# Output projection with stationary weights, fold by half rows of the array, and wider query groups in an 8-core vision tower kernel

### What is the reference?

```python
def tok(x, W, b):                      # 64 images, 64 patches of 768 values
    return einsum('bnp,dp->bnd', p, W) + b                     # 768 -> 256

def attn(x, W_qkv, W_out, b_out):      # 16 heads of 64
    q, k, v = split(einsum('bnd,ed->bne', x, W_qkv), 3)
    dots = einsum('bhid,bhjd->bhij', q, k) * d ** (-0.5)
    dots = where(dots >= kth_largest(dots, 6), dots, -max)     # top 10% of 64 keys
    out = einsum('bhij,bhjd->bhid', softmax(dots), relu(v))
    return einsum('bne,de->bnd', out, W_out) + b_out           # 1024 -> 256

def ffn(x, wf, uf, bf, ..., in_c):     # a recurrence over the 64 images
    def step(c, xt):
        ft = sigmoid(xt @ wf.T + c @ uf.T + bf)
        it = sigmoid(xt @ wi.T + c @ ui.T + bi)
        gt = tanh(xt @ wc.T + c @ uc.T + bc)
        return ft * c + it * gt
    c_final = scan(step, in_c, x)
    return tanh(x @ wo.T + c_final @ uo.T + bo)

h = tok(x, ...)
h = h + attn(layernorm(h), ...)
h = h + ffn(layernorm(h), ...)
```

### What does the change do?

Query groups are 4, 4, 8, 8 and 8 pairs instead of eight times 4, each half of a query with a bank of its own, and the evacuation takes all 128 partitions at once. Queries are kept without the zeros that stood in for the other head of a pair; fold multiplies each head (64 rows) on its half of the array's rows, the two heads alternating, each into its own bank. The projection holds the weights stationary and moves the attended rows (64 or 32 columns), so that its output is transposed; ScalarE reads it, a new step `lay` transposes it back with two f32 transposes of 128 rows, and VectorE adds it to the residual. The row groups are 4, 4, 4, 4, 4, 4, 4, 2, 2. The five bias rows come by two loads in the middle of the run, the last one is added by a matmul of 256 columns for each of four tiles. Loads and the orders of all engines are arranged anew; odd query groups keep their folded queries in the weights' staging buffer.

```diff
-QP = 4
-QROWS = QP * 2 * OWN
-ROW_GROUPS = (4, 4, 8, 4, 4, 4, 2, 2)
+Q_GROUPS = (4, 4, 8, 8, 8)
+Q_FIRST = tuple(sum(Q_GROUPS[:q]) for q in range(len(Q_GROUPS)))
+Q_ROWS = tuple(2 * OWN * n for n in Q_GROUPS)
+QROWS = max(Q_ROWS)
+FOLDS = tuple([(k, j, 512 // n) for k in range(2) for j in range(0, 8, 512 // n)] for n in Q_ROWS)
+ROW_GROUPS = (4, 4, 4, 4, 4, 4, 4, 2, 2)
...
+BIASES = GATES + 2 * DIM
+BIAS_CUTS = ((slice(0, DIM), 2 * SW), (slice(DIM, GATES), SW), (slice(GATES, GATES + DIM), SW * SA),
+             (slice(GATES + DIM, BIASES), SW))
...
-EMBEDS, QUERIES, PROJECTS, SPLITS = 3, 2, 4, 3
+EMBEDS, QUERIES, PROJECTS, SPLITS = 3, 2, 2, 3
...
-XB, XS, HB, ZB, SB, PB = 4, 3, 8, 12, 6, 3
+XB, XS, HB, ZB, SB, PB = 4, 3, 8, 16, 5, 3
...
-LOADS = ("x0 tok0 tok1 x1 small x2 v0 v1 x3 q0 q1 x4 k0 own0 k1 x5 own1 x6 own2 out0 out1 x7 own3 ffn0 ffn1 "
-         "x8 own4 rec0 rec1 x9 own5 ") + " ".join(f"x{p} own{p - 4}" for p in range(10, PAIRS)) + " own28 own29 own30 own31"
+LOADS = ("x0 tokb x1 tok0 tok1 v0 x2 x3 v1 x4 q0 q1 own0 x5 k0 k1 own1 own2 out0 x6 x7 out1 own3 own4 x8 ffn0 x9 own5 "
+         "ffn1 rec0 rec1 x10 x11 own6 x12 own7 small x13 x14 x15 x16 x17 x18 own8 own9 x19 x20 x21 own10 x22 x23 own11 "
+         "own12 own13 own14 own15 own16 own17 own18 x24 x25 own19 x26 own20 own21 own22 x27 x28 own23 own24 x29 own25 "
+         "x30 own26 own27 own28 x31 own29 own30 own31")
...
-        "embed:0:0 embed:0:1 embed:0:2 embed:1:0 embed:1:1 embed:1:2 embed:2:0 embed:2:1 embed:2:2 turn:0 embed:3:0 "
...
-        "values:31:1 turn_own:6 start:52 recur:52 attend:30 outx:0 start:53 recur:53 attend:31 outx:1 start:54 recur:54 "
-        "outx:2 project:7:0 start:55 recur:55 project:7:1 gates:7 start:56 recur:56 project:7:2 project:7:3 start:57 "
-        "recur:57 start:58 recur:58 turn_own:7 start:59 recur:59 outx:3 gates:8 start:60 recur:60 start:61 recur:61 "
...
+        "embed:0:0 embed:0:1 embed:0:2 embed:1:0 embed:1:1 embed:1:2 embed:2:0 embed:2:1 embed:2:2 embed:3:0 embed:3:1 "
+        "embed:3:2 turn:0 embed:4:0 embed:4:1 embed:4:2 values:0:0 turn:1 values:0:1 query:0:0 query:0:1 values:1:0 "
...
+        "attend:28 values:31:1 turnp:30 gates:6 start:48 recur:48 attend:29 turnp:31 start:49 recur:49 attend:30 "
+        "project:7:0 start:50 recur:50 project:7:1 attend:31 start:51 lay:7 recur:51 project:8:0 start:52 recur:52 "
+        "project:8:1 turn_own:7 start:53 recur:53 lay:8 start:54 recur:54 start:55 recur:55 turn_own:8 gates:7 start:56 "
+        "recur:56 outx:3 start:57 recur:57 start:58 recur:58 start:59 recur:59 gates:8 start:60 recur:60 start:61 "
...
-        qd = halves("qd", [P, HP, 2, QROWS])
-        qk = halves("qk", [P, 2, KD, 2 * QP, P])
+        qd = halves("qd", [P, HP, QROWS])
+        qk_even = halves("qk", [P, KD, 2 * max(Q_GROUPS), P])
+        qk_odd = [stage[:, n * P * max(Q_GROUPS) * KD // DIM // 4:(n + 1) * P * max(Q_GROUPS) * KD // DIM // 4, :].rearrange(
+            "p s c -> p (s c)").bitcast(F16).rearrange("p (k i r) -> p k i r", k=KD, r=P) for n in range(2)]
+        def qk(q):
+            return qk_odd if q % 2 else qk_even
...
-                for t, b in ((tokb, tok_b), (ffnbo, ffn_bo)):
-                    sp.dma_start(t[:], b.partition_broadcast(P)).then_inc(ld_small, 16)
                 sp.dma_start(c0[:], in_c).then_inc(ld_small, 16)
+                sp.wait_ge(zeroed, 1)
                 for row in (0, LOW_ROW):
-                    sp.dma_start(gateb_f[row:row + 1, 0:GATES], gate_b).then_inc(ld_small, 16)
-                    sp.dma_start(gateb_f[row:row + 1, GATES:GATES + DIM], out_b).then_inc(ld_small, 16)
+                    sp.dma_start(rowb_f[row:row + 1, :], row_b).then_inc(ld_small, 16)
...
+                s, rows = Q_FIRST[q] % ZB, Q_ROWS[q]
                 if n == 0:
...
-                    take("query", q)
-                s = QP * q % ZB
-                for j in range(HP // QUERIES * n, HP // QUERIES * (n + 1)):
+                take("query", q, n)
+                for j in range(HP // QUERIES):
                     for k in range(KD):
-                        last = mm3(wide(("query", q))[:, j * QROWS:(j + 1) * QROWS],
-                                   part(qw, lambda t: t[:, k, j * P:(j + 1) * P]),
-                                   part(zt, lambda t: t[:, k, s:s + QP, :].rearrange(
+                        last = mm3(wide(("query", q, n))[:, j * rows:(j + 1) * rows],
+                                   part(qw, lambda t: t[:, k, (HP // QUERIES * n + j) * P:(HP // QUERIES * n + j + 1) * P]),
+                                   part(zt, lambda t: t[:, k, s:s + Q_GROUPS[q], :].rearrange(
                                        "p s (i t) -> p (s i) t", t=TOKENS)[:, :, 0:OWN]), k == 0, k == KD - 1)
-                if n == QUERIES - 1:
-                    last.then_inc(query_done, 1)
+                last.then_inc(query_done, 1)
             def fold(q, c):
-                pe.wait_ge(query_lo, q + 1)
+                k, first, pairs = FOLDS[q][c]
+                rows = Q_ROWS[q]
+                pe.wait_ge(query_lo, QUERIES * (q + 1))
                 if q == 0:
                     pe.wait_ge(w_lo, weight_count("k1"))
-                take("fold", q, c)
-                k, j0 = c // 2, HP // 2 * (c % 2)
-                for j in range(HP // 2):
-                    last = mm3(wide(("fold", q, c))[:, j * P:(j + 1) * P],
-                               part(kw, lambda t: t[:, j0 + j, k * P:(k + 1) * P]),
-                               part(qd, lambda t: t[:, j0 + j, :, :].rearrange("p h r -> p (h r)")), True, True)
-                last.then_inc(fold_done, 1)
+                for u in range(2):
+                    take("fold", q, c, u)
+                for j in range(pairs):
+                    for n, (w, m) in enumerate(((0, 0), (0, 1), (1, 0))):
+                        for u in range(2):
+                            head = slice(HD * u, HD * u + HD)
+                            last = pe.matmul(wide(("fold", q, c, u))[:, j * rows:(j + 1) * rows],
+                                             kw[w][head, first + j, k * P:(k + 1) * P], qd[m][head, first + j, 0:rows],
+                                             start=n == 0, stop=n == 2)
+                            if n == 2 and j == pairs - 1:
+                                last.then_inc(fold_done, 1)
...
-            def project(r, n):
-                o = wide(("project", r))[own(r), 0:DIM]
-                if n == 0:
+            def project(r, d):
+                n = ROWS[r]
+                if d == 0:
                     pe.wait_ge(att_lo, FIRST_OF[r] + ROW_GROUPS[r])
                     if r == 0:
                         pe.wait_ge(w_lo, weight_count("out1"))
                         pe.wait_ge(bias_ok, 1)
                     take("project", r)
-                    pe.matmul(o, ones[:, 0:ROWS[r]], gateb[:, GATES:GATES + DIM], start=True, stop=False)
-                for j in range(HP // PROJECTS * n, HP // PROJECTS * (n + 1)):
-                    last = mm3(o, part(att, lambda t: t[:, r % 2, j, 0:ROWS[r]]), part(outw, lambda t: t[:, j, :]),
+                o = wide(("project", r))[:, d * P:d * P + n]
+                pe.matmul(o, rowb[:, GATES + d * P:GATES + (d + 1) * P], ones[:, 0:n], start=True, stop=False)
+                for j in range(HP):
+                    last = mm3(o, part(outw, lambda t: t[:, j, d * P:(d + 1) * P]), part(att, lambda t: t[:, r % 2, j, 0:n]),
                                False, j == HP - 1)
-                if n == PROJECTS - 1:
+                if d == KD - 1:
                     last.then_inc(project_done, 1)
+            def lay(r):
+                pe.wait_ge(project_read, r + 1)
+                take("lay", r)
+                for k in range(KD):
+                    last = pe.transpose(p_z[:, k * P:(k + 1) * P], projected[:, k, :], ident[:])
+                last.then_inc(laid, 1)
...
+                o = wide(("outx", n))[:, 0:DIM]
+                pe.matmul(o, ones[:], rowb[:, GATES + DIM:BIASES], start=True, stop=False)
                 for k in range(KD):
-                    last = mm3(wide(("outx", n))[:, 0:DIM], part(z2t, lambda t: t[:, n, k, :]),
-                               part(ffnw, lambda t: t[:, k, GATES:GATES + DIM]), k == 0, k == KD - 1)
+                    last = mm3(o, part(z2t, lambda t: t[:, n, k, :]), part(ffnw, lambda t: t[:, k, GATES:GATES + DIM]),
+                               False, k == KD - 1)
...
+        def folded(q, c, u):
+            return wide(("fold", q, c, u))[:, :].rearrange("p (j i t) -> p j i t", i=2 * Q_GROUPS[q], t=OWN)
+        def fold_place(t, q, c, u):
+            k, first, pairs = FOLDS[q][c]
+            return t[:, k, 0:2 * Q_GROUPS[q], :].rearrange("p i (j u t) -> p j u i t", u=2, t=OWN)[:, first:first + pairs, u, :, :]
+        def queried(q, n):
+            return wide(("query", q, n))[:, 0:HP // QUERIES * Q_ROWS[q]].rearrange("p (j t) -> p j t", t=Q_ROWS[q])
```

(159 more changed lines are left out.)

### Where does the old version spend its time?

One profiled execution on the slowest core, in us unless ns is written; L12 is line 12 of the kernel. 1 busy time (PEld: TensorE's weight loads), 2 busy tenths in 40 slices (PEclk: granted clock), 3 DMA queues, 4 the chain that ended last, 5 costly groups with the idle time before them and its releaser, 6 DMA issues.

```text
span 370.0 us, 15505 instructions; the slowest of 8 cores (366.6 to 370.0 us)
## 1 busy us (share of the span) xinstructions
PE 326.6 (88%) x5376; PEld 253.2 (68%) x5376; DVE 260.5 (70%) x915; ACT 205.2 (55%) x512; POOL 143.6 (39%) x346
## 2 busy tenths in 40 slices
PE   0648898799999999999999999999999999999762
PEld 0425676378897778775688876687867777778651
DVE  3245689998689777968567999757887867664433
ACT  4135779768577556657665777546454555422101
POOL 2244433996444634255642168312132012301001
PEclk9976999899999999999999999999999999999765
DMA  7697652113111111111211011000000000000001
GB/s 178 163 357 217 185 182 89 45 49 90 49 45 49 47 47 48 46 49 46 91 46 47 4 51 46 5 3 5 4 4 3 4 4 4 4 3 4 3 2 58
DMA packets 8739, 21.97 MB, mean 59 GB/s; under 512 B 1492, under 2 KB 2774, under 8 KB 8664
## 3 DMA queue, kind: packets, MB, share of 16 engines
q1 hardware_dynamic: 8664, 20.99, 18.9%
HBM read 19.93 MB, written 0.52 MB: 55 GB/s over the span
## 4 chain that ended last, share of the span: by engine, by line
PE 64%; DVE 11%; issue 9%; ACT 6%; POOL 3%; DMA 3%; SPq 1%; DVEq 1%; POOLq 0%; ACTq 0%
PE p_gates L728 6%; PE p_v L561 5%; PE p_wide L561 5%; PE p_gates L745 5%; PE p_v L563 5%; PE p_v L562 5%; PE p_wide L563 4%; PE p_wide L562 4%; PE p_embed L561 3%; PE p_embed L562 3%; PE p_embed L563 3%; DMA xf<-in_x 3%; PE p_attn L561 3%; PE p_attn L562 2%; PE p_attn L563 2%
## 5 line engine op out<-in xcount | busy, mean ns | idle before, releaser
L491 POOL TENSOR_TENSOR xs_lo<-xf,xs_hi 128x256 f16<-128x256 f32 x96 | 64.5, 694 | 38.2 <-ACT xs_hi L801 38.2
L561 PE MATMUL p_embed<-tokw_hi,xs_hi 128*128 128x256 f16 x168 | 47.3, 282 | 14.6 <-DVE tokw_lo L899 9.2
L818 ACT ACTIVATE vn_hi<-p_v 128x512 f16<-128x512 f32 x64 | 38.2, 596 | 26.0 <-PE p_v L563 24.9
L899 DVE SCALAR_TENSOR_TENSOR vn_lo<-p_v,vn_hi 128x512 f16<-128x512 f32 x64 | 43.8, 686 | 9.3 <-ACT vn_hi L818 8.7
L561 PE MATMUL p_v<-vw_hi,zt_hi 128*128 128x512 f16 x128 | 49.4, 386 | 0.3 <-DVE vn_lo L899 0.3
L562 PE MATMUL p_v<-vw_lo,zt_hi 128*128 128x512 f16 x128 | 49.3, 385 | 0.0
L563 PE MATMUL p_v<-vw_hi,zt_lo 128*128 128x512 f16 x128 | 49.0, 383 | 0.0
L562 PE MATMUL p_embed<-tokw_lo,xs_hi 128*128 128x256 f16 x168 | 47.5, 282 | 0.0
L563 PE MATMUL p_embed<-tokw_hi,xs_lo 128*128 128x256 f16 x168 | 47.4, 282 | 0.0
L728 PEld LDWEIGHTS p_gates<-state_halves,recw_lo 128*128 128x128 f16 x768 | 31.3, 96 | 13.5 <-issue 10.3
L728 PE MATMUL p_gates<-state_halves,recw_lo 128*128 128x8 f16 x768 | 34.2, 167 | 5.1 <-DVE state_halves L1062 5.1
(11 more groups left out here) (151 smaller groups left out, 1081.0 us busy)
## 6 DMA issues: line engine op xcount, KB each, us to landing
xf<-in_x SPq DMA_DIRECT2D x32, 384.0 KB, 3.4
stage<-in_v_w SPq DMA_DIRECT2D x2, 512.0 KB, 12.7
stage<-in_q_w SPq DMA_DIRECT2D x2, 512.0 KB, 10.7
stage<-in_k_w SPq DMA_DIRECT2D x2, 512.0 KB, 11.0
hown<-h SPq DMA_DIRECT2D x64, 8.0 KB
stage<-in_out_w SPq DMA_DIRECT2D x2, 512.0 KB, 9.5
stage<-in_ffn_w SPq DMA_DIRECT2D x2, 512.0 KB, 6.3
stage<-in_rec_w SPq DMA_DIRECT2D x2, 512.0 KB, 4.5
```

Source lines behind the costliest of these rows:

```text
L491: pool.tensor_tensor(xs[1][:, p % XS, cut], xf[:, p % XB, cut], xs[0][:, p % XS, cut], ALU.subtract).then_inc(x_lo, 1)
L561: pe.matmul(o, sh, mh, start=start, stop=False, skip_group_check=skip)
L818: act.activation(vn[0][:, p % VB, 512 * hf:512 * hf + 512], p_v[hf][:, :], ACT.Relu).then_inc(v_hi[hf], 1)
L899: return dve.scalar_tensor_tensor(out=o, in0=src, scalar=scale, in1=hi, op0=op, op1=ALU.subtract)
```

### What were the times without the change?

| | |
|---|---|
| time, median of 3 runs | 371.23 us (370.47 to 371.67) |
| the profiled execution, its own time | 371.6 us |
| its span on the slowest core | 370.0 us (cores 366.6 to 370.0) |
| PE busy | 326.6 us, 88% |
| DVE / ACT / POOL busy | 260.5 / 205.2 / 143.6 us |
| chain that ended last | PE 64%, DVE 11%, issue 9%, ACT 6%, POOL 3%, DMA 3% |
| PE idle before the first embedding | 9.2 us, until the low halves of the embedding weights |
| PE idle at 20 us and at 28.5 us | 4.6 us (low half of the patches), 4.8 us (normalized rows) |
| matmuls of fold / query / projection | 384 of 128 columns / 384 of 64 / 192 of 256 and 8 for the bias |
| f32 transposes `p_turn<-ident,z` | x64, four of them in 0.60 us |

### Faster or slower?

Change in run time: -2.9%.

The changed kernel takes 359.78 us (359.67 to 360.91, 4 runs) against 370.88 us of the kernel before in the same job: ratio 0.9705, 95% interval 0.9679 to 0.9732, so 11.1 us less. The profiled execution's spans are 356.1 to 359.3 us on the eight cores, against 366.6 to 370.0. Single executions in which the cores of a die show a lower clock and take 12 to 25 us longer are left out of all times and ratios.

A forecast was written before the change was run, and what follows sets the result against it. TensorE was taken to bound the kernel until the recurrence does at the end. Sum: 371.2 - 6.3 (projection) - 6 (fold) - 1.5 (start) + 0.5 (output bias matmuls) + 2.5 (end) = 360.4 us; predicted 360.5, from 353 to 368.

The forecast's parts named there:

- The projection: Projection matmuls: 200 of 256 columns cost 22 us; narrower ones about 13 plus 2.7 for transposes, saving 6.3 us.
- The fold: Fold matmuls: two heads at once save 8 us, less about 2 us for changes between half and full rows, leaving 6.
- The step that the two heads run at once: In the fold, both heads run at once on their halves of the array; the 288 matmuls of 128 columns save 8 us.
- the step that the 192 matmuls of 64 columns would save little: In the fold, these matmuls save little from overlap, as two starts cost 0.05 us anyway.
- The two changes of mode: Around the fold, changes between half and full rows take back about 2 us of its saving.
- The start: Start of the kernel: new loads and order may close part of 18.6 us of idle time, saving 1.5 us.
- The end: End: more recurrence steps stand alone, eleven not seven after the last projection, which takes a longer way; 2.5 us lost.
- The rival for a slower kernel: Halves don't overlap, switches cost, groups of 8 pairs make the recurrence run late: about 374 us; slower given 0.05.

### Why was the prediction right?

The time, 359.78 us, came out 0.7 us from the forecast 360.5, and the main reason was the forecast one. Several terms were missed in size, that of the end in part in its mechanism too, and the misses largely cancel.

**The cause of the outcome.** The kernel is 11.1 us faster because TensorE's (PE's) queue of matmuls bounds its middle, and the change takes 15.9 us out of that queue (325.6 to 309.7 us busy, mean of the cores), 11.0 of them ahead of step 44 of the recurrence, which starts 10.6 us earlier. That the queue bounds is shown at steps 28 to 33 of the recurrence by adding to it: 6.0 us of matmuls more there made the kernel 4.8 us slower. For the rest of the stretch from 100 us to step 44 it is read from the trace, where PE is busy 94 to 99% of the time. That most of the gain is two heads of the fold (queries times key weights) running at once on the two halves of the array is shown by taking only the alternation of the heads away: 366.86 us against 359.78 us. By the ratios that is 6.8 of the 11 us; the new projection, 7.2 us less in the queue, and the other terms make up the rest, and behind step 44 about 5 us of the saved work turn into idle time. Smaller query evacuations, the groups of 8 pairs and the bias loads were not tested by themselves.

**The projection: 6.3 us were forecast, 7.2 us measured.** Forecast were 22 us before against 13 and 2.7 for the transposes after. Measured were 23.8 against 13.2 and 3.4. Starts 0.03 us apart for 64 columns instead of 0.11 for 256 held exactly. With the old form put back into the new order the kernel took 376.73 us, 16.5 more by the ratios; 10.5 us of that is queue, as there it also runs for nine row groups instead of eight, 1.8 is other work, some of it at half clock, and 2.9 is idle time, above all PE waiting for a bank that VectorE frees late.

**The fold: 6 us were forecast, 8 us measured.** The step that the two heads run at once, which no row of before showed, was right: the pairs of 128 columns stand 56 ns apart, as the single matmuls did. Wrong was the step that the 192 matmuls of 64 columns would save little, as two starts would cost 0.05 us anyway. Pairs of 64 columns stand 29 ns apart, so they saved 96 x 0.029 = 2.8 us. Two starts on different halves don't add up: in many pairs of 64 columns the second starts 3 ns after the first and the next pair 26 ns after that. The two changes of mode, put at 2 us, cost more, about 2.8: each of the 16 visits to the fold shows 0.08 to 0.10 us before its first matmul beyond the usual distance, and 0.09 behind its last (148 ns from the last start of 128 columns, where 52 or 53 would be usual). No row of before had shown such a change; the 2 us had no row behind them. The Trainium skill, "TensorEngine Tiling (Array Packing)", section "Key Properties", says that a change of tiling mode drains the engine; the trace agrees, with these 0.17 to 0.19 us for both changes. So fold went from 21.9 to 12.5 us, and some 1.3 us of entering stand with its neighbours, which leaves 8.

The Trainium skill, "TensorE: Matmul & The Clock Gate", says in the table of its section "Why this matters for your kernels" that matmuls of few rows run concurrently when each has its own row group, with starts at most 4 ns apart. By that rule the heads overlap, and they do; many starts are 3 to 4 ns apart here, but others are up to 20, at no cost to the pair; there the measurement holds.

**The start: 1.5 us were forecast.** The first embedding starts 3.8 us later; the patches of the second pair now come ahead of the weights. After it most waits are shorter (means of the cores): the later ones of the embeddings fell from 3.3 to 1.4 us and those for normalized rows from 4.8 to 1.5, but those for the attention weights grew from 4.1 to 5.1. Until step 0 of the recurrence all waits together with the start fell from 24.0 to 22.6 us, 1.4 us (2.5 on the slowest cores). The sign and the size were right; 1.8 us come back as waits between steps 0 and 44. No run isolated the load order.

**The end: 2.5 us were forecast, about 5 measured.** This is the largest miss, and its mechanism was right only in part. From step 44 on, 61.1 us remained before and 61.3 after, although the slowest core's PE had 4.9 us less work in that part. The forecast named more steps of the recurrence that stand alone at the end. That is seen from step 54 on: PE has 2.9 us less work and 2.8 us more idle time, in the same 23.3 us. A step that stands alone takes 2.25 us or more, set by the state's way through ScalarE, VectorE and back, and PE is idle in it for 1.15 to 1.44 us. With 6.5 us of matmuls added between steps 54 and 59 the kernel took only 1.2 us more: there PE doesn't bound. The forecast had nothing for steps 44 to 54: PE has 2.1 us less work and 2.2 us more idle time there (0.4 us before, 2.6 after), among it on the slowest core a wait of 0.6 us for attended rows ahead of the projection and one of 0.9 us whose cause the trace doesn't show. That the chain of the state sets the time of these ten steps is not shown and not likely: PE is busy 91% of them, and with the old form of the projection, 3.4 us more work, they took 3.6 us longer. Nor was the work that left this part mostly projection: that with its transposes is 1.4 us of the 4.9; 2.8 us are values and 2.0 gates and output matmuls, mostly done ahead of step 44 now, and the recurrence's own matmuls took 1.2 us more. As the savings were 2.9 us larger than forecast (7.2 and 8 against 6.3 and 6) and this term 2.5 us larger, they cancel, and the closeness of the total is in part luck.

**The rival for a slower kernel** (no overlap, costly switches, a late recurrence, 374 us) failed at its first step, as the heads do overlap. Even with most of the overlap taken away (fold 20.5 us, against 12.5 with it and 21.9 before) the kernel took 366.86 us, less than before, and step 0 of the recurrence came 3.7 us earlier (96.8 against 100.5), not later.

### What carries over to other kernels?

Two products over 64 rows, one on each half of the array, alternating and each into its own bank, cost what one costs, even when each moves only 64 columns (29 ns a pair); do it in long visits, as each visit costs 0.17 to 0.19 us. Hold the larger operand still when the other has at most 64 columns, as here, but count the transposes back (3.4 us here) and see who frees the bank. Price queue time only up to the point where a serial chain takes over, here the recurrence's last ten steps: what is saved behind that point becomes idle time, and matmuls put there cost little (6.5 us of them cost 1.2).

### What did the runs show of the hardware that was not expected?

- Less matmul work can be no faster. With 6.45 us of long matmuls left out in the middle the kernel took 360.04 us against 359.78: two or three gaps of 0.3 to 0.7 us appeared, the granted clock fell from 1.00 to 0.50 for 10.2 us on seven cores, and the slower matmuls and some waits ate the gain. In the run with work added at the same place the clock stayed at 1.00, so for a test of what bounds TensorE adding work was the safer way here.
- The half clock costs by columns. From the starts of equal neighbours on all cores: 8 and 32 columns 25 ns at full clock and 27 at half, 64 columns 29 and 53, 256 columns 109 and 213, 512 columns 216 and 427. So the changed kernel's last 44 us at half clock (19 before) cost the recurrence's matmuls, of 8 columns there, at most 1.9 us in all (51.4 against 49.5).
- Distances below 25 ns were seen only between the two halves: no kind of matmul over all rows has a median distance under 25 ns, while the 64-column ones on half rows average 14.6 ns from start to start.
